# An adaLN block with a two-way state-space scan and a mixture of experts: first slot table built two steps earlier, nine expert weights and rows loaded during the scan

### Which function is being tuned?

```python
h = _layernorm(x, axis=-1) * (1 + ca) + sa
x = x + ga * _L0_attn_ref(h, ...)       # zxbcdt = u @ in_proj_w.T; y_fw + y_bw; @ out_proj_w.T
h = _layernorm(x, axis=-1) * (1 + cb) + sb
gate_logits = jnp.einsum('bsd,ed->bse', h, gate_w) + gate_b + expert_bias
top_idx = jnp.argmax(gate_logits, axis=-1)
for e in range(NUM_EXPERTS):
    mask = (top_idx == e)[..., None].astype(x.dtype)
    hh = jax.nn.relu(jnp.einsum('bsd,df->bsf', h, w1[e]) + b1[e])      # 128 -> 512
    y = jnp.einsum('bsf,fd->bsd', hh, w2[e]) + b2[e]                   # 512 -> 128
    out = out + mask * y
x = x + gb * out
```

### What was edited?

- `first_table` with its constants moves from step 15, chunk 2, to step 13, chunk 2 of GpSimd's program; its buffers get space of their own. `taken_tiles` goes into the place that it leaves.
- The first nine slots get nine weight buffers (four of them over the input x, which groups 0 to 4 have used) and nine row buffers. The sync engine reads all nine table entries at once, loads seven w1, then w2 when the last taps are done, then the nine rows when chunk 55 is gated, and the last two w1 when chunk 59 is. Before, everything but w2 waited for the last chunk. The row ring shrinks from 13 to 11, the w1 ring grows from 4 to 9.
- TensorE and ScalarE take the first slots and the last groups in another order, and TensorE reads the expert numbers of the first slots ahead.
- In the 30 other slots the token numbers are copied by VectorE and no longer by GpSimd, and each has an entry of its own.

```diff
-RR = 13
-RW = 4
+RR = 11
+RW = 9
...
+        region_mid = sb("region_mid", [P, NE])
+        whole = sb("whole", [P, NE])
+        prefix = sb("prefix", [P, 3, NE // 2 + NE])
+        used = sb("used", [P, NE])
+        coef1 = sb("coef1", [P, NE])
+        slot_i = sb("slot_i", [P, NSLOT])
+        slot_at1 = sb("slot_at1", [P, K1])
+        behind1 = sb("behind1", [P, 2, K1, NE])
+        summed = sb("summed", [P, 3, 2 * K1 * NE // 2])
+        slot_r1 = sb("slot_r1", [P, 2, K1], mybir.dt.int32)
...
         rr = ZS[:, 0:RR * ROW].rearrange("p (a c) -> p a c", a=RR)
-        w1t = [HT[:, a * W1C:(a + 1) * W1C] for a in range(RW - 1)] + [ZS[:, RR * ROW:RR * ROW + W1C]]
-        ZUSED = -(-(RR * ROW + W1C) // DI)
-        assert (RW - 1) * W1C <= NBLK * BLK
+        XS = xs[:, :, :].rearrange("p t c -> p (t c)")
+        w1t = ([HT[:, a * W1C:(a + 1) * W1C] for a in range(3)] + [XS[:, a * W1C:(a + 1) * W1C] for a in range(4)]
+               + [ZS[:, RR * ROW + a * W1C:RR * ROW + (a + 1) * W1C] for a in range(2)])
+        XGROUPS = -(-4 * W1C // (BT * DM))
+        RR_DONE = CHUNKS + TPB + -(-RR * ROW // DI) - BT
+        W1_DONE = CHUNKS + TPB + -(-(RR * ROW + 2 * W1C) // DI) - BT
+        assert len(w1t) == RW and 3 * W1C <= NBLK * BLK and W1_DONE < NCH
...
             sp_.wait_ge(s_firstv, 1)
+            first = [first_row(s) for s in range(K1)]
+            sp_.wait_ge(s_mv2, XGROUPS)
+            for s in range(7):
+                load_w1(s, first[s])
+            sp_.wait_ge(s_tap, HALO * NH * NSTEP)
+            sp_.wait_ge(s_tapb, HALO * NSTEP)
+            sp_.dma_start(w2s[:, :, :, :], w2).then_inc(s_wf, 16)
+            sp_.wait_ge(s_yz, RR_DONE)
             landed(sp_, FIRSTG)
             for s in range(K1):
-                first = first_row(s)
-                load_rows(s, first)
-                if s < RW:
-                    load_w1(s, first)
-            for s in range(RW, K1):
-                load_w1(s, first_row(s))
+                load_rows(s, first[s])
+            sp_.wait_ge(s_yz, W1_DONE)
+            for s in range(7, K1):
+                load_w1(s, first[s])
             sp_.wait_ge(s_tabv, 1)
-            ahead = [first_row(s) for s in range(K1, K1 + 2)]
-            for s in range(K1, K1 + RW):
-                load_w1(s, ahead[s - K1] if s < K1 + 2 else first_row(s))
+            first = [first_row(s) for s in range(K1, K1 + 4)]
+            for s in range(4):
+                load_w1(K1 + s, first[s])
             landed(sp_, B * NBLK)
             sp_.wait_ge(s_pad, 16)
             sp_.wait_ge(s_fresh[NFRESH], 16 * NE)
-            for s in range(K1, NSLOT):
-                first = ahead[s - K1] if s < K1 + 2 else first_row(s)
-                load_rows(s, first)
-                if s >= K1 + RW:
-                    load_w1(s, first)
+            for s in range(4):
+                load_rows(K1 + s, first[s])
+            for s in range(K1 + 4, NSLOT):
+                at_row = first_row(s)
+                load_rows(s, at_row)
+                load_w1(s, at_row)
...
                     raw_bc_there(S + 2)
                     taps_bc(S + 2, 2)
+                if S == LAST - 2 and j == 2:
+                    first_table()
                 if j == 3 and S + 2 < NSTEP:
                     taps_bc(S + 2, 1)
                 if S == LAST:
                     if j == 0:
                         table_constants()
                     if j == 2:
-                        first_table()
+                        taken_tiles()
                         forward_norms(LASTG, 0, 2)
                         scatter(g2)
                     if j == 3:
...
             scatter(LASTG - 2, 3, BT)
-            taken_tiles()
-            assert nf[0] == NFIRST, nf[0]
...
-            def token_numbers(s):
-
-                hold(pool, s_rb[s % RR], 16 * (s // RR + 1))
-                if s >= K1 + 4:
-                    hold(pool, s_out[(s - K1) % 4], 16 * ((s - K1) // 4))
-                pool.tensor_copy(tok[:, (s - K1) % 4, :], rr[:, s % RR, 2 * DM:2 * DM + 1]).then_inc(s_tok, 1)
...
-            for s in range(K1):
+            for s in range(NSLOT):
                 put(s)
-            for s in range(K1, NSLOT):
-                token_numbers(s)
-                if s > K1:
-                    put(s - 1)
-            put(NSLOT - 1)
             hold(pool, s_put1, 16 * K1)
...
-            out_T(LASTG, 0)
             rows_T(0)
             rows_T(1)
+            out_T(LASTG, 0)
+            rectify(0, 0)
             forward(LASTG, 2, BT)
-            rectify(0, 0)
             rectify(0, 1)
+            rectify(1, 0)
             out_T(LASTG, 1)
-            rectify(1, 0)
             rectify(1, 1)
+            keep_sum(0)
+            rows_T(2)
             second_T(LASTG - 1)
-            rows_T(2)
-            keep_sum(0)
             rectify(2, 0)
+            rectify(2, 1)
             rows_T(3)
-            rectify(2, 1)
             keep_sum(1)
+            rectify(3, 0)
             second_T(LASTG, 0)
-            rectify(3, 0)
             rectify(3, 1)
             rows_T(4)
             keep_sum(2)
+            rectify(4, 0)
             second_T(LASTG, 1)
-            NACT = 3
-            for s in range(NACT, K1):
+            rectify(4, 1)
+            rows_T(5)
+            keep_sum(3)
+            for s in range(4, K1):
                 if s + 1 < K1:
                     rectify(s + 1, 0)
                     if s + 2 < K1:
                         mm.then_inc(s_h1a, 1)
...
+            def expert_of(s):
+                return pe.value_load(entry(s, 1), min_val=0, max_val=NE - 1)
+
+            def down(s, e):
 
                 if s == 0:
                     pe.wait_ge(s_wf, 16)
                     pe.wait_ge(s_b2, 10)
-                e = pe.value_load(slot_r[0:1, 1, s:s + 1], min_val=0, max_val=NE - 1)
                 if s >= 2:
...
             pe.wait_ge(s_firstv, 1)
+            e = [expert_of(s) for s in range(4)]
             turn_rows(0)
             turn_rows(1)
+            hidden(0)
             ranks(LASTG - 2)
-            hidden(0)
             out_proj(LASTG, 0)
+            hidden(1)
             y_turn(LASTG, 1)
-            hidden(1)
+            down(0, e[0])
+            turn_rows(2)
             out_proj(LASTG, 1)
             h2_turn(LASTG - 1)
-            turn_rows(2)
-            down(0)
+            hidden(2)
             logits(LASTG - 1)
-            hidden(2)
             turn_rows(3)
-            down(1)
+            down(1, e[1])
+            hidden(3)
             h2_turn(LASTG, 0)
-            hidden(3)
+            turn_rows(4)
+            down(2, e[2])
             ranks(LASTG - 1)
-            turn_rows(4)
-            down(2)
+            hidden(4)
             h2_turn(LASTG, 1)
+            turn_rows(5)
             logits(LASTG)
-            hidden(4)
-            turn_rows(5)
-            down(3)
+            down(3, e[3])
             ranks(LASTG)
-            NPE = 4
-            for s in range(NPE, K1):
+            for s in range(4, K1):
+                e = expert_of(s)
                 if s + 1 < K1:
                     hidden(s + 1)
...
                                   ALU.is_ge).then_inc(s_flag, 1)
+                if s == K1:
+                    dve.wait_ge(s_tok, K1)
+                dve.tensor_copy(tok[:, s - K1, :], rr[:, s % RR, 2 * DM:2 * DM + 1]).then_inc(s_tok, 1)
```

More of the change, by code:

```diff
@@ L395, in build @@
         s_over = sem("s_over")
+        s_prep = sem("s_prep")
         s_pad = sem("s_pad")
@@ L428, in build @@
         K2 = NSLOT - K1
[L429 to L432, removed]
         tiles_gt = over(NE * NM).rearrange("p (e m) -> p e m", e=NE)
@@ L436, in build @@
         cum = over(NE)
-        coef = over(2 * NE).rearrange("p (k e) -> p k e", k=2)
-        used = over(NE)
+        coef = over(NE)
         gain = over(NE)
-        slot_i = over(NSLOT)
         slot_at = over(K2)
         slot_of = over(K2 * NE).rearrange("p (s e) -> p s e", e=NE)
-        behind1 = over(2 * NE * K1).rearrange("p (k s e) -> p k s e", k=2, e=NE)
         behind = over(2 * NE * K2).rearrange("p (k s e) -> p k s e", k=2, e=NE)
         slot_v = over(2 * K2).rearrange("p (k s) -> p k s", k=2)
-        slot_r = over(2 * NSLOT).bitcast(mybir.dt.int32).rearrange("p (k s) -> p k s", k=2)
+        slot_r = over(2 * K2).bitcast(mybir.dt.int32).rearrange("p (k s) -> p k s", k=2)
         upto = over(NE * NE).rearrange("p (e f) -> p e f", e=NE)
@@ L455, in build @@
         tok1 = over(K1).bitcast(mybir.dt.int32).rearrange("p (a c) -> p a c", a=K1)
-        tok = over(4).bitcast(mybir.dt.int32).rearrange("p (a c) -> p a c", a=4)
+        tok = over(K2).bitcast(mybir.dt.int32).rearrange("p (a c) -> p a c", a=K2)
         yo2 = over(2 * DM).rearrange("p (a c) -> p a c", a=2)
@@ L515, in take, with entry @@
                 eng.wait_ge(s_free[u % 2], u // 2)
+        def entry(s, k):
```

(65 more changed lines are left out.)

### Where does the old version spend its time?

How to read it: one execution, slowest core, us unless ns; L and a number is a source line. 1 busy time by engine, 2 the same in 40 slices (tenths; PEclk the granted TensorE clock), 3 DMA queues, 4 the chain that set the end, 5 groups by cost and what they waited for, 6 DMA issues and landing times. The chain is left out here.

```text
span 428.2 us, 10519 instructions
## 1 busy us (share of the span) xinstructions
PE 386.2 (90%) x3056; PEld 351.4 (82%) x3056; DVE 346.5 (81%) x1016; ACT 297.5 (69%) x854; POOL 323.4 (76%) x494
## 2 busy tenths in 40 slices
PE   7988899997998899698998988999969999999990
PEld 6757789897898698687898887899959989999990
DVE  6698689997979999988888978897876674777880
ACT  3787899778799988678587888988634643444430
POOL 4766985799985989589898988879874667666661
PEclk9999999999999999999999999999986999999996
DMA  8999999999930000010100010005026665877730
GB/s 223 323 335 335 334 334 334 334 331 324 325 95 0 2 2 0 2 51 2 38 15 26 25 52 2 0 2 199 1 93 208 163 195 169 246 225 216 227 123 1
DMA packets 54856, 63.29 MB, mean 148 GB/s; under 512 B 4604, under 2 KB 47868, under 8 KB 54672
## 3 DMA queue, kind: packets, MB, share of 16 engines
q1 hardware_dynamic: 50384, 55.63, 43.4%
q0 software_dynamic: 2832, 6.50, 4.2%
q10 hardware_dynamic: 1584, 0.50, 0.5%
HBM read 20.97 MB, written 42.09 MB: 147 GB/s over the span
## 5 line engine op out<-in xcount | busy, mean ns | idle before, releaser
L693 POOL TENSOR_TENSOR accb<-accb,prod 128x512 f32<-128x512 f32 x48 | 61.4, 1279 | 28.1 <-ACT accb L1068 24.4
L1941 DVE SCALAR_TENSOR_TENSOR bank<-raw,cw,bank 128x512 f32<-128x512 f32 x96 | 72.0, 750 | 2.3 <-ACT bank L1078 0.9
L729 POOL TENSOR_SCALAR lseg<-strict,av 128x128 f32<-128x128 f32 x128 | 47.9, 388 | 3.5 <-DVE av L1900 1.5
L1494 PE MATMUL bank<-skip,cx 128*128 128x128 f32 x256 | 41.1, 283 | 6.9 <-DVE st L1987 6.6
L873 POOL DMA_INDIRECT routed_rows<-rows,rowat x32 | 33.4, 1045 | 15.5 <-issue 8.1
L970 POOL DMA_INDIRECT out_dram<-raw x30 | 29.2, 974 | 21.0 <-POOL raw L963 8.3
L1117 ACT ACTIVATE xt<-bank,dtv 128x128 f32<-128x128 f32 x128 | 39.5, 362 | 5.5 <-PE bank L1473 5.2
L1726 PE MATMUL bank<-raw 128*128 x312 | 43.2, 282 | 0.0
L1494 PEld LDWEIGHTS bank<-skip,cx 128*128 128x128 f32 x256 | 33.6, 191 | 9.8 <-DVE st L1987 9.0
L1510 PE MATMUL bank<-xt,ms 128*128 128x128 f32 x256 | 39.0, 275 | 0.0
L1487 PE MATMUL bank<-incl,lseg 128*128 128x128 f32 x256 | 38.9, 274 | 0.0
(11 more groups left out here) (269 smaller groups left out, 1149.1 us busy)
## 6 DMA issues: line engine op xcount, KB each, us to landing
routed_rows<-padrow SPq DMA_DIRECT2D x32, 1040.0 KB, 12.3
hT<-in_w_dram SPq DMA_DIRECT2D x30, 258.0 KB, 3.2
zs<-routed_rows SPq DMA_DIRECT2D x39, 130.0 KB, 2.6
zs<-in_w_dram SPq DMA_DIRECT2D x9, 258.0 KB, 3.0
raw<-in_w_dram SPq DMA_DIRECT2D x1, 2048.0 KB, 7.6
xs<-in_u_dram SPq DMA_DIRECT2D x3, 512.0 KB, 8.7
routed_rows<-padrow SPq DMA_DIRECT2D x8, 130.0 KB, 2.7
xs<-in_u_dram SPq DMA_DIRECT2D x2, 256.0 KB, 4.6
```

The lines of the kernel that those rows point to most:

```text
L693: pool.tensor_tensor(accb[:, :], accb[:, :], prod[:, :], ALU.add).then_inc(s_tapb, 1)
L729: last = pool.tensor_scalar(lseg[:, Q % LA, h, :], strict[:, d, :], av[:, b, col(d, h, t)], 1.0, ALU.mult, ALU.mult)
L1494: last = pe.matmul(bank[4 + Q % 2][:, h * HD:(h + 1) * HD], cx[:, S % 2, h, c0:c0 + P], skip[:, d * NH + h, :], start=(h == 0), stop=False ...
L1941: dve.scalar_tensor_tensor(out=acc(S, g)[:, :], in0=raw[:, g, c0:c0 + BLK], scalar=cw[:, d, g, k:k + 1], in1=acc(S, g)[:, :], op0=ALU.mult ...
```

### How fast was the old version?

| | |
|---|---|
| time, median of 3 (lowest, highest) | 432.09 us (428.52, 434.97) |
| profiled execution: its time / span in the trace | 429.9 / 428.2 us |
| busy share of the span: TensorE, VectorE, ScalarE, GpSimd | 90%, 81%, 69%, 76% |
| mean granted TensorE clock, share of full speed | 0.979 |
| last chunk's gate ends on VectorE (end of the stream) | 316.80 us |
| first slot work on TensorE / end of the first nine slots | 320.05 / 350.72 us |
| warm-up multiplications, 52 records | 350.72 to 356.69 us |
| first rows of the other 30 slots issued by DMA; turned on TensorE | 351.23; 356.52 us |
| one of the 30 slots in the steady part (410.61 to 412.62 us on TensorE) | 2.01 us |
| last indirect store ends on GpSimd | 420.54 us |

### What did the forecast say?

The prediction took TensorE to be the bound where the change acts, with GpSimd lacking room at the table's new place. It summed 432.1 - 8 (first slots) + 5 (stall) + 1 (clock) = 430 us, within 2%.

### Did it help?

The kernel now needs 1.4% more time.

| | before | after |
|---|---|---|
| time, median of 10 (lowest, highest) | 432.88 us (428.52, 436.79) | 438.49 us (435.20, 442.31) |
| ratio after / before, 95% interval | | 1.0141 (1.0091 to 1.0190) |
| profiled execution: its time / span | 429.9 / 428.2 us | 433.79 / 432.0 us |
| mean granted TensorE clock | 0.979 | 0.973 |
| A: deviation of step 13 on GpSimd to the stream's last turn on TensorE | 45.57 us (271.04 to 316.61) | 50.42 us (272.33 to 322.75) |

The change made the kernel slower by 1.4%. The ratio compares executions in the fast state alone, so it is not the quotient of the two medians. The stretches A, B and C are cut at the same instructions in both traces. A grew by 4.85 us, B shrank by 2.07 us, C by 0.28 us. What lies before A is longer by 1.29 us, though the change does nothing there; together these make the 3.8 us between the two spans.

What follows compares the result with a forecast made beforehand.

Steps and rivals of the forecast that it cites:

- way to a slower kernel: Strongest slower case: stall 6 us plus 3 of clock, end gain cut to 4, copy 4.5 us: 441.5 us; no chance given.
- VectorE's chain: In the slower case, VectorE's placing and norms cut the gain at the end to 4 us.
- the added copy: VectorE's copy in the 30 later slots: falls into its waits; in the slower case 0.15 us each, 4.5 us.
- The stall: Step 14: the table on GpSimd makes ScalarE's deviations late; stream stalls about 5 us, plus 1 us counted for the clock.
- Nothing given back in step 15: The time the table leaves in step 15 gains nothing, since GpSimd isn't late there.
- The gain behind the stream: First slots just behind the stream: waits, half clock and late expert numbers go, about 8 us, all reaching the end.
- waits for rows: TensorE's waits of 2.81 and 1.48 us for the rows of the first two slots go.
- half clock: TensorE's clock, 0.50 then 0.66 of full speed for ten microseconds behind the stream, returns to full: about 3.3 us gained.
- expert numbers read late: At the first slots, some 0.5 us of late reads of expert numbers go.
- a change without a stall: The case that the stall in step 14 does not appear: 424 us; no chance given.
- The clock: Behind the stream, full clock returns with the waits gone; behind the stall, a lowered clock costs 2 to 3 us, 1 counted.
- The later slots: The 30 slots behind TensorE's warm-up stay at 2 us each, VectorE's added copy falling into its waits.

### Why was the prediction wrong, and where it was right?

**The outcome.** A gain of 2 us was forecast, to 430 us, and the kernel became slower, 438.49 against 432.88 us. The main cause is the place of the first slot table. Its 5.6 us on GpSimd stand in step 13 between the taps that GpSimd had waited 4.07 us for and the reciprocal deviations that ScalarE needs next. ScalarE then waited 4.51 us, TensorE stood idle for 3.59 us, and the clock fell to half behind it. The kernel before with the table alone moved there took 439.12 us, 6.8 us over the 432.3 us that the kernel before took beside it. With the table moved ahead of the taps, and all else as changed, the kernel took 432.01 us. The stretch from the stream's end to the first of the other 30 slots gave back 2.07 us where 8 were forecast, so it didn't pay for the stall.

**The range: luck.** The range of 2% around 430 us ends at 438.6 us and just holds 438.49, by its width alone. The prediction's way to a slower kernel, 441.5 us, took 9 us for the stall, 4 us for the gain, cut by VectorE's chain, and 4.5 us for the added copy. The stall was smaller, the copy cost nothing, and the gain was cut further and by other things.

**The stall: right in mechanism, near in size.** The prediction named GpSimd's lack of room, ScalarE's slack of 1.1 us on the deviations and a stall of 5 us, plus 1 for the clock: 6 in all. The trace has the deviations 5.7 us late and ScalarE waiting 4.51 us for them. The stretch that holds the stall, from step 13 to the stream's last turn, is 4.85 us longer, clock included, and 5.9 us longer with the table alone moved. What the prediction didn't say is that GpSimd's idle time of 4.05 us stood just ahead of the table's new place. The estimate came from reading which engine waited for which product of the moved work, and by how much it had been early.

**Nothing given back in step 15: right behind the stream.** With the table alone moved, the stretch behind the stream took 34.34 us, and 34.11 before. In the steps before that a small gain can't be told from the stall.

**The gain behind the stream: the step that failed.** The prediction took 8 us off: 4.3 us of waits for rows, 3.3 us of half clock and 0.5 us of expert numbers read late. The trace gives 2.07 us: from the stream's last turn to the warm-up multiplications it is 32.04 us after and 34.11 before. The rows were there in time, as forecast, but the change also has TensorE read four expert numbers into registers in front of the first turn, where no multiplication is queued to cover them. They cost 2.28 us of idle time, 0.57 us a read, so of 4.3 us of waits only 2.0 went. Half clock stayed: two stretches of 4 us at a granted clock of 0.57 cost some 3.3 us, an estimate by the prediction's own working (TensorE's 4.00 and 3.57 us of busy time, times 0.43), as much as it took off. With the 0.5 us for reads that stood late before, that leaves 2.5 us of the 8, and 2.07 were measured. The prediction had seen the read-ahead in the diff and entered it only as that gain of 0.5 us. With the reads put back where they were, the kernel took 433.55 us, 4.9 us less, and the stretch from the stream's last turn to the warm-up 28.90 us in place of 32.04: 3.1 us of the 5.9 by which the term was too large. (The second of the two stretches at half clock is gone there. It is gone as well with the table ahead and the reads as changed, so what makes it isn't shown.) With the table ahead of the taps as well it took 27.93 us, a gain of 6.2 us over before, so even then 8 was 1.8 us too much. Of that, 0.7 us are the reads, back before `down` (the second layer's multiplications): 1.1 us in four gaps, where the kernel before had 0.9 in two and 0.5 less was forecast. The whole kernel then took 428.14 us, and not the 424 that the prediction gave for a change without a stall.

The Trainium skill, DMA: Bandwidth & Descriptors, Latency and other measured facts, gives about 600 ns as the floor of a `tensor_load`; it doesn't say whether that is the instruction behind the reads here. The 0.57 us a read measured here lie 5% below it. By that figure four reads would be, as an estimate, 2.4 us.

**The clock: told too simply.** The prediction let the clock follow the idle time and saw it return to full speed when the waits go. It fell behind the stall in every run that had it. But it also fell behind the stream with the reads put back, where the idle times were 0.58 and 0.26 us, and didn't with the reads put back and the table ahead of the taps, with the same idle times there. Why it fell in the one and not in the other isn't shown. The Trainium skill, TensorE: Matmul & The Clock Gate, Part 1, says that the throttled level is the default and activity releases it, with two levels only. The windows agree where they hold one level: 1.00 or 0.50.

**The later slots: right.** The warm-up and the 30 slots with VectorE's added copy took 68.57 us, and 68.85 before.

**The sum.** 432.1 - 8 + 5 + 1 gave 430. With the measured terms (-2.1 in place of -8, +4.85 in place of +6, -0.3) it is 434.6. The two traced executions differ by 3.8 us in span: 2.5 us in these terms and 1.3 us ahead of step 13, where nothing was changed. The timed medians differ by 5.6 us. A second traced execution of the changed kernel had the same stretches within 0.15 us. The rest is of the size of the clock: the median of the mean granted clock is 0.962 over the changed kernel's ten timed executions and 0.973 over 19 of the kernel before. Over 434 us that is 4.8 us, as an estimate that takes TensorE to be the bound throughout; for the two traced ones, with 0.973 and 0.979, it is 2.6 us. In which stretch the untraced executions lose it, and whether by the change or by chance, isn't shown. Traces of three of the other kernels have the clock down ahead of step 13 and reach it 2.5 to 3.3 us later than the kernel before.

### What carries over to other kernels?

Before moving work to an earlier place on an engine that "has idle time", find that idle time in the order of its instructions: right behind a wait of 4 us the table made the next product 5.7 us late and the stretch 5 to 6 us longer, in front of the same wait 2.7 us late and 1.6 us longer. Follow the first product behind the new place to its reader and compare the shift with the slack there. Look too at where a register read is put when it is moved ahead: here, in front of the first multiplication after a drained queue, each of four reads was 0.57 us of idle time. And a stretch at half clock isn't gained because the wait in front of it goes: here the clock fell behind the stream without that wait.

### What did the runs show of the hardware?

- Reading a number from memory into a register of TensorE's sequencer: 0.57 us each when nothing is queued (four in 2.28 us, and in 2.19 us in a second execution). Where single reads stand before `down` among multiplications, most show no idle time, and the others 0.15 to 0.50 us. In front of a first layer's multiplications the changed kernel has one that shows 0.43 us, and 0.68 us with the table moved ahead.
- The granted clock fell to 0.50 in one kernel and not in another behind the same two idle times of 0.58 and 0.26 us. Behind the same idle time of 3.59 us the half clock lasted about 3 us in one kernel and over 6 us in two others. So a clock term read from one execution is uncertain by a microsecond or two.
- The time of an execution goes with its mean granted clock: the changed kernel's ten timed executions run from 435.20 us at 0.977 to 442.31 us at 0.959, and all four with the reads put back and the table ahead of the taps took 427.58 to 429.71 us, at 0.979 or 0.980.
